# Store and stack-load issues of an attention kernel moved from SyncE to ScalarE

**Trace summary.** How to read it: one execution, slowest core, us unless ns; L and a number is a source line. 1 busy time by engine, 2 the same in 40 slices (tenths; PEclk the granted TensorE clock), 3 DMA queues, 4 the chain that set the end, 5 groups by cost and what they waited for, 6 DMA issues and landing times.

```text
span 722.9 us, 15717 instructions
## 1 busy us (share of the span) xinstructions
PE 517.9 (72%) x4316; PEld 412.7 (57%) x4316; DVE 472.3 (65%) x2638; ACT 336.0 (46%) x926; POOL 360.4 (50%) x434
## 2 busy tenths in 40 slices
PE   1446774959587696696867957878625999999940
PEld 1224553736365464474645745556515999999840
DVE  5535755759496696876957868569873655655525
ACT  2214433435253353443534535335423887887830
POOL 5022524437365474664645746457661555546530
PEclk9997978889798899988988989699956999999975
DMA  8326384855535645446355444450012222222229
GB/s 207 105 75 161 94 221 110 230 154 163 156 102 146 142 133 151 116 140 172 94 149 137 132 142 119 126 157 18 17 55 52 69 74 63 72 72 67 66 67 293
DMA packets 129566, 87.04 MB, mean 120 GB/s; under 512 B 11978, under 2 KB 122008, under 8 KB 129480
## 3 DMA queue, kind: packets, MB, share of 16 engines
q1 hardware_dynamic: 124632, 76.96, 39.9%
q0 software_dynamic: 4416, 8.87, 4.1%
q10 hardware_dynamic: 432, 0.21, 0.1%
HBM read 68.34 MB, written 18.19 MB: 120 GB/s over the span
## 4 chain that ended last, share of the span: by engine, by line
SPq 42%; DMA 23%; PE 13%; DVE 8%; issue 7%; ACT 3%; POOL 2%; DVEq 1%; POOLq 0%; ACTq 0%
SPq L372 21%; DMA part_scr<-qk_p 9%; SPq L401 8%; SPq L402 8%; DMA score<-in_bias_dram 6%; DMA y_scr<-y_g,dest_i 5%; PE s_ps L1418 5%; PE m L1431 4%; SPq L384 3%; DVE score L880 1%; POOL y_scr L595 1%; DMA score<-y_scr 1%; PE t_ps L1273 1%; SPq L474 1%; DVE resid L1209 1%
## 5 line engine op out<-in xcount | busy, mean ns | idle before, releaser
L880 DVE CUSTOM_DVE_ANT_0 score<-s_ps,score 128x128 f32<-128x128 f32 x512 | 133.2, 280 | 137.7 <-DMA score<-in_bias_dram 100.4
L516 POOL TENSOR_TENSOR score<-score,top 128x512 f32<-128x512 f32 x128 | 133.9, 1049 | 35.0 <-DVE top L880 34.4
L1259 PE MATMUL s_ps<-mask_b,ident_b 128*128 128x512 bf16 x128 | 55.5, 434 | 108.1 <-DMA k_st<-part_scr 91.6
L595 POOL DMA_INDIRECT y_scr<-y_g,dest_i x72 | 77.2, 1073 | 78.3 <-ACT y_g L764 57.0
L644 ACT ACTIVATE prob<-t_ps 128x512 f32<-128x512 f32 x128 | 75.9, 593 | 31.2 <-PE t_ps L1273 31.1
L1273 PE MATMUL t_ps<-ident_r,score 128*128 128x128 f32 x512 | 88.2, 298 | 1.7 <-DVE gamma L854 1.7
L1418 PE MATMUL s_ps<-h_mt,score 128*128 128x128 f32 x576 | 78.9, 281 | 4.9 <-ACT h_mt L750 4.9
L756 ACT ACTIVATE hid<-s_ps,score 128x128 f32<-128x128 f32 x288 | 81.9, 374 | 0.1
L1259 PEld LDWEIGHTS s_ps<-mask_b,ident_b 128*128 128x128 bf16 x128 | 13.4, 104 | 111.8 <-DMA k_st<-part_scr 95.1
L1431 PE MATMUL m<-score,hid 128*128 128x128 f32 x576 | 76.4, 276 | 0.7 <-ACT hid L756 0.7
L1180 DVE COPY score<-w_e 128x1156 f32 x72 | 55.4, 770 | 32.1 <-issue 31.9
(11 more groups left out here) (195 smaller groups left out, 1103.7 us busy)
## 6 DMA issues: line engine op xcount, KB each, us to landing
score<-in_bias_dram SPq DMA_DIRECT2D x64, 512.0 KB, 9.7
part_scr<-qk_p SPq DMA_DIRECT2D x32, 192.0 KB
q_st<-part_scr SPq DMA_DIRECT2D x64, 96.0 KB
k_st<-part_scr SPq DMA_DIRECT2D x64, 96.0 KB
rows_in<-rows_scr SPq DMA_DIRECT2D x72, 69.0 KB, 1.9
w_e<-in_exp_w_dram SPq DMA_DIRECT2D x16, 256.0 KB, 4.6
score<-y_scr SPq DMA_DIRECT2D x6, 512.0 KB, 6.9
x_in<-in_x_dram SPq DMA_DIRECT2D x16, 128.0 KB
```

What stands on the lines that cost most here:

```text
L516: nc.gpsimd.tensor_tensor(sl, sl, top[:, n.ring(2), 4 * c:4 * c + 4].unsqueeze(2).broadcast_to((P, 4, P)), ALU.subtract).then_inc(g_sub, 1)
L595: nc.gpsimd.indirect_dma_start(y_scr[:, :], bass.IndirectOffsetOnAxis(ap=dest_i[:, n.ring(4):n.ring(4) + 1], axis=0), y_g[:, n.ring(4)], N ...
L880: ins = nc.vector.tensor_tensor_reduce(score[:, n.ring(4), h, :], s_ps[c % 2][:, k * P:(k + 1) * P], score[:, n.ring(4), h, :], 1.0, -3.4e ...
L1259: mm(ps[:, :], ident_b[:], mask_b[:, j_r, b].unsqueeze(1).broadcast_to((P, 4, P)), start=True, stop=False, skip_group_check=True)
```

**Starting point.**

- time, median of 3 (lowest to highest): 731.21 us (725.65 to 734.6)
- profiled execution: time, span: 724.62 us, 722.9 us
- busy: PE, DVE, ACT, POOL: 517.9, 472.3, 336.0, 360.4 us
- share of the chain that ended last: SyncE's queue (SPq), DMA, PE: 42%, 23%, 13%
- DMA queue of SyncE (q1): 76.96 MB, 39.9% of 16 engines' span
- DMA queue q10: 0.21 MB, 0.1%

**Task.**

```python
x = _ln(src) * (1.0 + scale) + shift
q = (x @ Wq + bq).reshape(B, S, N_HEAD, HEAD_DIM).transpose(0, 2, 1, 3)
k = (x @ Wk + bk).reshape(B, S, N_HEAD, HEAD_DIM).transpose(0, 2, 1, 3)
...
scores = jnp.einsum('bhqd,bhkd->bhqk', q / math.sqrt(HEAD_DIM), k)
scores = scores + attention_bias
scores = jnp.where(src_mask, -jnp.inf, scores.astype(jnp.float32))
probs = jax.nn.softmax(scores, axis=-1).astype(v.dtype)
ctx = jnp.einsum('bhqk,bhkd->bhqd', probs, v)
...
ff = _gelu2(h @ W1 + b1) @ W2 + b2
...
gates, idx = jax.lax.top_k(probs, TOPK)
hid = jax.nn.relu(jnp.einsum('nd,edf->nef', h_flat, exp_w1) + exp_b1)
eout = jnp.einsum('nef,efd->ned', hid, exp_w2) + exp_b2
y = jnp.einsum('ned,ne->nd', eout, combine)
```

**Modification.** The two stores and the twelve stack loads leave SyncE's program and go into ScalarE's (act), between its activations. Stores: in an even slot, after the first exponential. Loads: four in the same even slot after the third exponential; in the odd slot that follows two after the first exponential, four after the second and two after the third. The wait on parts_stored now stands on ScalarE. The bias loads, input loads and weight loads stay on SyncE. A pair's stores were issued at the end of an odd slot and are now in the even slot behind it.

```diff
-            def store_parts(j):
-
-                if not isinstance(j.v, int) or j.v >= 2:
-                    sp.wait_ge(stack_loaded[j.ring(2)], 16 * 12 * (j.turn(2)))
-                settle(sp, j)
-                sp.wait_ge(v_part, 4 * (j.v + 1))
...
-            def load_stack(j):
-                r = j.ring(2)
-                sp.wait_ge(parts_stored, 32 * (j.v + 1))
...
-                for hh in range(2):
-                    for s0, n_sl in ((0, 3), (3, 3), (6, 2)):
...
@@ SyncE's slot
-                if not s.odd:
-                    if s.pair(2):
-                        load_stack(s.pair(2))
                 if s.batch(-2) and not (isinstance(s.i, int) and s.batch(-2).v < 2):
                     load_bias(s.batch(-2))
-                if s.odd and s.pair(3):
-                    store_parts(s.pair(3))
@@ ScalarE
+            def store_parts(j):
+
+                r = j.ring(2)
+                if j.v >= 2:
+                    act.wait_ge(stack_loaded[r], 16 * 12 * j.turn(2))
+                act.wait_ge(v_part, 4 * (j.v + 1))
+                for half in range(2):
+                    act.dma_start(part_scr[r, 3 * half:3 * half + 3].rearrange("a p t -> p a t"),
+                                  qk_p[:, :, half, :]).then_inc(parts_stored, 16)
+
+            def load_stack(j, hh, s0, n_sl):
+                r = j.ring(2)
+                act.wait_ge(parts_stored, 32 * (j.v + 1))
+                wait(act, p_s, 8 * (j.v - 1))
+                base = r * 6 * PART + hh * 64 * 2 * P
+                rows = slice(64 * hh + HD * s0, 64 * hh + HD * (s0 + n_sl))
+                q_src = bass.AP(tensor=part_scr.tensor, offset=base + Q_PART[s0] * PART,
+                                ap=[[0, n_sl], [8 * 2 * P, HD], [1, 8 * 2 * P]])
+                k_src = bass.AP(tensor=part_scr.tensor, offset=base + 3 * PART,
+                                ap=[[PART, n_sl], [8 * 2 * P, HD], [1, 8 * 2 * P]])
+                act.dma_start(q_st[rows, r].rearrange("p a t -> p (a t)"), q_src).then_inc(stack_loaded[r], 16)
+                act.dma_start(k_st[rows, r, hh].rearrange("p a t -> p (a t)"), k_src).then_inc(stack_loaded[r], 16)
@@ ScalarE's slot
                 if p:
                     exps(p, 0)
+                if not s.odd and s.pair(2):
+                    store_parts(s.pair(2))
+                if s.odd and s.pair(1):
+                    load_stack(s.pair(1), 0, 6, 2)
                 if not s.odd and s.pair(4):
...
                 if p:
                     exps(p, 1)
+                if s.odd and s.pair(1):
+                    load_stack(s.pair(1), 1, 0, 3)
+                    load_stack(s.pair(1), 1, 3, 3)
                 n = s.batch(2)
...
                 if p:
                     exps(p, 2)
+                if not s.odd and s.pair(2):
+                    load_stack(s.pair(2), 0, 0, 3)
+                    load_stack(s.pair(2), 0, 3, 3)
+                if s.odd and s.pair(1):
+                    load_stack(s.pair(1), 1, 6, 2)
                 n = s.batch(4)
```

**Effect.** The kernel now needs 7.7% more time.

The kernel became slower: 785.89 us (median, 784.69 to 787.36) against 728.7 us (725.65 to 734.6; the 731.21 above was the median of the first three of these four), a ratio of 1.0775 (95% interval 1.0695 to 1.0855). The prediction was 692 us.

The account below looks back on a forecast made before the run. SyncE's serial queue was taken as the limit, 29.2 us a pair; 23 without the pause plus 3 for ScalarE's issues gave 26. Over 15 pairs 48 us, likelier 40, off 731: 692 us, range 655 to 750.

Parts of the forecast that it names:

- What bounds the stage: Attention stage: SyncE's queue sets the pace, its issues, stores' landing and stack loads in series taking 29.2 us a pair.
- What the move removes: Steady pair: stores, their landing and stack loads leave SyncE, about 15 us remain; without the 6 us pause about 23 us.
- The last loads come one chunk before PE needs them: End of a pair's stack loads on ScalarE: issued one chunk ahead of PE; no separate cost given.
- ScalarE's issues: ScalarE's program: 14 issues of about 0.7 us, some 10 us a pair, exposed cost estimated at 3 us a pair.
- The way to the slower side that was named: ScalarE's issues wait behind SyncE's long bias issues, twice a pair about 4 us: 34 us, half hidden 31, near 755; slower 0.22.
- The 23 us that the prediction gave a pair: Steady pair without the pause of PE and VectorE: 29.2 − 6, about 23 us.

**Why the prediction was wrong.**

The prediction was 692 us, a gain of 40; the kernel took 785.89 us, 57 more than the 728.7 before. The main cause: the stack loads, which bring q and k back from the DRAM scratch, land slowly, because each goes through only two or three of the 16 DMA engines. The move left that as it was and put the last load closer to its use, which made PE's wait for the stacks over the fifteen distances from the first pair to the last 115.7 us in place of 91.6. That is 24 of the 57 us by which these distances grew. The move also put the loads' twelve issues a pair between ScalarE's activations, to which most of the other 33 us go. A steady pair took 34.3 us in place of 29.2. With nothing but the two outer dimensions of the loads' source swapped, so that more engines share each load (wide loads below; narrow as they were), the kernel before takes 627.48 us and the changed one 674.25.

**What bounds the stage: wrong, and the step that failed.** The prediction read SyncE's queue as the limit, because its issues filled a pair of 29.2 us without a gap, and took 6 us of idle PE and VectorE as the price of that. It saw that transfers held the bias issues back, and did not ask which transfers. The queue was full because it was held back. Each stack load runs on two or three of the 16 DMA engines: with only stack loads issued, the DMA queue's share of 16 engines was 17.9%. With the two outer dimensions of their source swapped (8 outside in place of 3 or 2) and everything still issued by SyncE, the kernel took 627.48 us in place of about 729, a pair 24.0 us, and the longest bias issue fell from 11.8 to 3.0 us. The busy issue queue was a symptom. In both kernels the stacks landed 11 to 14 us after the last issue began; the trace of the kernel before had that (last issue from 293.6 on, PE back at 307.1), and it was not read.

The load of these engines can be estimated. Eight of the twelve loads bring 96 KB over three engines, four 64 KB over two: 32 KB an engine, so 384 KB pass through the two engines that all of them would share. At the 23 GB/s an engine that the kernel before shows, that is an estimated 17 us of a pair, and beside it comes their part of 2 MB of bias, of the stores and of x_in. The trace doesn't name engines, but it bears the estimate out: in the kernel before, from 200 to 460 us, the stack loads' packets were in flight for 169 of 260 us, 18.8 us a pair, and in 96% of that time at most three at once, as if all loads shared three engines; with the swap it was often up to eight, and the median packet took 159 ns in both.

The Trainium skill (DMA: Bandwidth & Descriptors, section "Why a DMA increments its semaphore by 16 and not by 1") says that a DMA is split over the largest number of engines, at most 16, that divides the slowest dimension of both its sides, and that these are the lowest-numbered ones. By that rule the loads of 24 and 16 rows from a source of 3 or 2 outer elements use three and two engines, and eight after the swap. This case agrees: 2.5 to 2.9 engines busy and at most three packets at once before the swap, over 5 engines in the mean and seldom more than eight packets after it.

**What the move removes: wrong.** It was to take the wait for the stacks, some 6 us a pair, away. PE's wait for them grew from 5.6 to 7.7 us a pair. Moving an issue to another queue leaves the bytes on the same engines: with the loads handed back to SyncE at the same late places the last one took 11.5 us to land, with ScalarE 11.3. The Trainium skill (DMA: Bandwidth & Descriptors, section "Issuing engines are not separate DMA queues") says that DMAs of all issuing engines run on the same 16, and the two landings agree.

**"The last loads come one chunk before PE needs them": counted as nothing, and it was the other half of that step.** The last one was issued 3.7 us before PE ran out of work and took 11.3 us to land, a wait of 7.6; in the kernel before it was issued 7.9 us ahead and was there after 13.5, a wait of 5.6. With the last eight loads issued earlier, the last one 10.0 us ahead, the wait fell to 4.7 us and the kernel to 756.71 us, with 15.5 us of landing: the backlog, not the issue, set the end. Bias packets mixed into that backlog: with an eighth of the bias bytes the landing took 6.5 us and the kernel 717.77 us.

**ScalarE's issues: right, near the size.** The prediction put 3 us a pair on fourteen issues of 0.7 us. With wide loads, where nothing waits for the landing, a pair took 27.3 us with the twelve load issues on ScalarE and 24.0 us with them on SyncE in about the same places, the stores on ScalarE in both: 3.3 us, which in the wide kernel's chain stand as load issues in front of an activation that PE waits for. It was to be paid out of a gain of 6 that did not come. In the real, narrow kernel it is less sharply seen: handing the loads back gave 775.87 us, only 10 us less. What is not waiting for the stacks fell there by 2.4 us a pair over the whole stage, as it should, but the wait grew by 1.6.

**The way to the slower side that was named: not seen.** ScalarE's issues were to wait behind long bias issues of SyncE. The stores are the issues of ScalarE that meet long bias issues. Here two of them stand inside two bias issues (SyncE's timeline, then ScalarE's):

```profile
364.56 5.76 SPq L372 DMA_DIRECT2D score<-in_bias_dram  x2
```

```profile
368.25 0.90 ACTq L614 DMA_DIRECT2D part_scr<-qk_p  x2
```

From 200 to 460 us a store issue took 0.37 to 0.50 us and a q load issue 0.63 to 0.73, while bias issues took up to 5.2 us. The load issues hardly ever fall into a long bias issue, so only the stores test this.

**The sum, as it came out.** "Steady" is the distance of a pair in the middle of the stage. The other columns are means of the fifteen distances from PE's first scores of the first pair to those of the last: PE's wait for the stacks before a pair's scores, and the rest (mean less wait, each rounded by itself).

| kernel | time, us | steady | mean | wait for stacks | rest |
|---|---|---|---|---|---|
| before | 728.7 | 29.2 | 29.1 | 6.1 | 23.0 |
| changed | 785.89 | 34.3 | 32.9 | 7.7 | 25.2 |
| changed, loads handed back to SyncE | 775.87 | 31.6 | 32.1 | 9.3 | 22.8 |
| changed, last loads earlier | 756.71 | 31.8 | 31.0 | 5.1 | 26.0 |
| changed, an eighth of the bias bytes | 717.77 | 28.5 | 28.3 | 4.0 | 24.3 |
| changed, wide loads | 674.25 | 27.3 | 25.8 | 0.5 | 25.3 |
| changed, wide loads handed back to SyncE | 645.05 | 24.0 | 24.2 | 1.1 | 23.1 |
| before, wide loads | 627.48 | 24.0 | 23.4 | none | 23.4 |

The 23 us that the prediction gave a pair without its wait for the stacks is what the rest was before, 23.0; but the wait did not go, and the rest grew. So the slowdown has two parts. The rest is 22.8 to 23.4 us in all four kernels with the load issues on SyncE and 24.3 to 26.0 in all four with them in ScalarE's program: 2.2 us a pair, 33 us in fifteen, from 23.0 to 25.2. The wait of PE for loads that land late through two or three DMA engines, now issued closer to their use, is 1.6 us a pair longer, 24 us in fifteen. (The rest also holds what a lower granted clock costs, 0.85 over a pair against 0.88; that part was not separated.) In the steady pairs alone it is 3.0 and 2.1 of 5.1 us, as the early pairs of the kernel before were themselves long, up to 32.3 us. The gain that was expected is missing because that landing, not SyncE, was the limit before.

Handing the issues alone back to SyncE loses in the first pairs much of what it saves: there PE waited 10.5 to 13.6 us for the stacks in four pairs, against 7.0 to 8.6. Why the stacks come so late in just these pairs was not tried.

**What to carry to other kernels.**

An issue queue that is full need not be the limit: see first whether its long issues shrink once the transfers get through, and measure the time from the last issue to the consumer's start. If the DMA share stands near 2/16 or 3/16 while transfers are awaited, look at the outer dimensions of their access patterns before moving them to another queue. Moving issues into a compute engine's program costs their issue time there, 2.2 to 3.3 us a pair for twelve of 0.67 us here, and so has to be paid by a wait that it really removes.

**What had not been expected of the hardware.**

Swapping two dimensions of a DRAM source, with the same bytes, rows and issues, was worth 101 us of 729 (ratio 0.8621), more than anything done to the place or the queue of the loads. A bias load's issue was held for up to 11.8 us in the kernel before, and for 3.0 us at most from 150 to 350 us once the stack loads used more engines. And the granted clock over a pair rose from 0.88 to 1.00, the full 2.4 GHz, once PE no longer ran dry in each pair.
